# Class scores in runs of 16 queries, and both parts' maxima in one block order

## The chip, the cores and the metric

One NeuronCore of a Trainium2 chip runs the whole kernel. The metric is the device time of one execution in microseconds; lower is better. Engines are called as the profile calls them: PE (TensorE; PEld is its weight load), DVE (VectorE), ACT (ScalarE), POOL (GpSimd) and SP (SyncE, which issues DMAs).

## The reference

Input is x of 8 batches x 512 positions x 128 features. The block is a layer norm, attention with 16 heads of 64, a residual with a layer norm, a linear layer with a low-rank addition, and again a residual with a layer norm.

```python
pos = jnp.arange(seq_len); seg = pos // 64
local = seg[None, :] == seg[:, None]
diff = jnp.abs(pos[None, :] - pos[:, None])
dil = (diff > 0) & (diff % 4 == 0) & (diff <= 4 * 64)
mask = jnp.where(local | dil, 0.0, -jnp.inf)
scores = jnp.einsum('bqhd,bkhd->bhqk', q, k) * scaling + mask[None, None]
attn = jax.nn.softmax(scores, axis=-1)
out = jnp.einsum('bhqk,bkhd->bqhd', attn, v).reshape(B, S, H * Dh) @ w_o
...
x = x + layernorm(attn_out(layernorm(x)))
x = x + layernorm(x @ (W + up_aux @ lora_up @ lora_down @ down_aux).T + b)
```

So a query sees its own segment of 64 positions (the local part) and, over up to four segments, the positions of its own residue modulo 4 (the class part).

## The kernel before

**Work units.** A batch has 8 groups of two heads; 8 batches give 64 units. Everything is software-pipelined by steps: in step s each engine works on several units at fixed lags (projection LAG_Y = 5, scores LAG_S = 6, shift and exponential LAG_SHIFT = 7, attention LAG_PV = 9). The order on each engine is the program's order in its `step` function, and engines wait for each other through counting semaphores only.

**One unit.** `project` makes y for two heads into the PSUM tiles `work[0]` and `work[1]` (queries on the columns). ACT copies them to `y_sb` (L690) and rounds them to `y_hi` (L694); POOL subtracts for the remainder `y_lo` (L391). `class_scores` (L455) and `local_scores` (L462) write scores with keys on the partitions and queries on the columns into `score`, 128 x 1536: 1024 class columns in four blocks, one for each residue r, and 512 local columns. A mask product (L472) opens the class banks. Half of the local columns belong to partitions 0 to 63, half to 64 to 127.

**The softmax shift.** A query's maximum lies across partitions. DVE transposes `score` in blocks of 32 x 32 (`turn`, L797), takes the maximum of each block's rows (L802: `blk_max`, 128 x 48), moves the four groups of 32 partitions onto partitions 0 to 31 with four one-element reductions (`maxima`, L810: `quad_max`), and in `shifts` reduces class (L818) and local (L822) blocks apart into `neg_max`, because their blocks hold queries in different orders, transposes both (L826), and takes the smaller of the two (L834: `shift`, 8 x 128, f16). SP copies `shift` by a DMA (L319) into row 0 of `y_lo`, so that the third score product (`shift_class`, `shift_local`) subtracts it on PE. ACT takes the exponential (L710), rounds it to `p_hi` (L699), POOL subtracts for `p_lo` (L398). PE multiplies with the values (`attend_class` L499, `attend_local` L515), ACT copies z (L705), and `output` (L524) gives the unit's share of the result in `work[0]` and `work[1]`.

**What closes the loop.** `add_even` on DVE (L778 to L789) scales head 0's share out of `work[0]` and adds it into `att`; it stands between `maxima` and `shifts` in DVE's order. ACT scales head 1's share (L720), POOL adds it (L404). The next step's `project(py, 0)` writes `work[0]` again, so `bank_free` makes PE wait for `added`, the semaphore of `add_even`'s last instruction. PE's order in a step: mask product and first class product, then `bank_free` and `project(py, 0)` (L449 to L451), second class product, local product, `project(py, 1)`, local product, attention, the shift products, output.

**Steps of other kinds.** Of every 8 steps, one (here called new) transposes the next batch's input on `work[0]` (L554) ahead of `project`, and DVE makes the remainders `xT_lo`, `xC_lo` (L841, L843); one (called tail) runs the linear layer of a finished batch (L560, L573, L854). POOL's small work for these, `att` (L385), `x_mid` (L421), `x_out` (L432) and the reciprocal roots (L377), stands in its order ahead of the next step's `y_lo`.

Of the kernel before, what the change touches and what calls it, by code (L numbers as in the profile page):

```python
# [23 lines left out]
F16 = mybir.dt.float16  # L24
# [6 lines left out]
SEG = 64  # L31
# [63 lines left out]
def dilated_attention_lora_block(nc, x, w_q, w_k, w_v, w_o, ffn_w, ffn_b, lora_down, lora_up, down_aux, up_aux, out):  # L95
# [14 lines left out]
    with ExitStack() as ctx:  # L110
# [16 lines left out]
        mask = sb("mask", [P, P], BF16)  # L127
# [49 lines left out]
        y_hi = [sb(f"y_hi{i}", [P, HG, NP, DIL, 32], F16) for i in range(4)]  # L177
        y_lo = [sb(f"y_lo{i}", [P, HG, NP, DIL, 32], F16) for i in range(4)]
        turned = sb("turned", [P, SC])
        blk_max = sb("blk_max", [P, NBLK])  # L180
        quad_max = sb("quad_max", [32, 4, NBLK])
        neg_max = sb("neg_max", [32, 2 * P])
        neg_maxT = sb("neg_maxT", [32, 2 * P])
        shift = [sb(f"shift{i}", [HG * NP, P], F16) for i in range(2)]
# [157 lines left out]


        @block.gpsimd
        def _(pool):
# [4 lines left out]
            pool.memset(neg_max[:], 0.0)  # L350
            pool.memset(xn[:], 1.0)
# [4 lines left out]
            own = mask[:].rearrange("k (s i) -> k s i", i=SI)  # L356
            pool.affine_select(out=own, in_=own, compare_op=ALU.is_ge, fill=0.0, base=0,
                               pattern=[[-SI, N_SEG], [0, SI]], channel_multiplier=1).then_inc(const_step, 1)
# [3 lines left out]
                               pattern=[[SI, N_SEG], [0, SI]], channel_multiplier=-1).then_inc(const_step, 1)  # L362
            pool.wait_ge(const_step, 5)
            pool.affine_select(out=mask[:], in_=mask[:], compare_op=ALU.is_ge, fill=MASKED, base=SEG,
                               pattern=[[1, P]], channel_multiplier=-1).then_inc(const_step, 1)
            pool.wait_ge(const_step, 6)
            pool.affine_select(out=mask[:], in_=mask[:], compare_op=ALU.is_ge, fill=MASKED, base=SEG,
                               pattern=[[-1, P]], channel_multiplier=1).then_inc(const_ready, 1)
# [10 lines left out]
            def step(i, s):  # L379
# [7 lines left out]
                if p.valid(TOTAL):  # L387

                    wait_step(pool, y_hi_ready, p, 1, 1)
                    wait_step(pool, shifted, p, 1, -3)  # L390
                    pool.tensor_tensor(y_lo[p.s % 4][:].rearrange("d h p r x -> d (h p r x)"), y_sb[p.s % 2][:].rearrange("d h n -> d (h n)"),  # L391
                                       y_hi[p.s % 4][:].rearrange("d h p r x -> d (h p r x)"), ALU.subtract).then_inc(y_lo_ready, 1)
# [49 lines left out]
        def _(pe):  # L442
            pe.wait_ge(const_ready, 1)

            def project(p, h):

                head = h * PAIRS_W + p.g
                xh, xl = (t[p.par][:].rearrange("d r (p x) -> d p r x", x=32) for t in (xC_hi, xC_lo))
                pe.matmul(work[h][:], g_hi[:, head, :], xh, start=True, stop=False)  # L449
                pe.matmul(work[h][:], g_lo[:, head, :], xh, start=False, stop=False)  # L450
                pe.matmul(work[h][:], g_hi[:, head, :], xl, start=False, stop=True).then_inc(y_done, 1)  # L451

            def class_scores(p, xC, y, end):
                for r in range(DIL):
                    pe.matmul(score[p.s % 2][:, r * HG * P:(r + 1) * HG * P], xC[p.par][:, r, :],  # L455
                              y[p.s % 4][:, :, :, r, :].rearrange("d h p x -> d (h p) x"), start=False, stop=end and r % 2 == 1, skip_group_check=True)

            def local_scores(p, xT, y, first, end):
                to = score[p.s % 2][:, CLS:SC].rearrange("k (h p t) -> k h p t", h=HG, p=NP)
                for pr in range(NP):  # L460
                    for half in range(2):
                        last = pe.matmul(to[half * SEG:(half + 1) * SEG, :, pr, :], xT[p.par][:, (2 * pr + half) * SEG:(2 * pr + half + 1) * SEG],  # L462
                                         y[p.s % 4][:, :, pr, :, half * SI:(half + 1) * SI],
# [3 lines left out]
            def scores_begin(p):  # L467
# [199 lines left out]
        def _(act):  # L667
            def step(i, s):
# [15 lines left out]
                if py.valid(TOTAL):  # L684
# [9 lines left out]
                    act.activation(y_hi[py.s % 4][:].rearrange("d h p r x -> d (h p r x)"), y_sb[py.s % 2][:].rearrange("d h n -> d (h n)"), ACT.Copy).then_inc(y_hi_ready, 1)  # L694
# [60 lines left out]
        def _(dve):  # L755
# [37 lines left out]
            def turn(p):  # L793
# [7 lines left out]
                wait_step(dve, quad_max_ready, p, 4, 0)  # L801
                dve.tensor_reduce(blk_max[:], turned[:].rearrange("q (b k) -> q b k", k=32), AX_X, ALU.max).then_inc(blk_max_ready, 1)  # L802

            def maxima(p):
# [3 lines left out]
                wait_step(dve, neg_max_ready, p, 2, 0)  # L808
                for kq in range(4):
                    dve.tensor_reduce(quad_max[:, kq, :], blk_max[32 * kq:32 * kq + 32, :].unsqueeze(2), AX_X, ALU.max).then_inc(quad_max_ready, 1)  # L810

            def shifts(p):

                wait_step(dve, quad_max_ready, p, 4, 4)
                wait_step(dve, neg_maxT_ready, p, 1, 0)
                cls = quad_max[:, :, 0:CLS // 32].rearrange("q k (r b) -> q r b k", r=DIL)
                to = neg_max[:, 0:P].rearrange("q (r b) -> q r b", r=DIL)[:, :, 0:HG * NP]
                dve.tensor_reduce(to, cls, AX_X, ALU.max, negate=True).then_inc(neg_max_ready, 1)  # L818
                loc = quad_max[:, :, CLS // 32:NBLK].rearrange("q (s k) (b t) -> q s t b k", s=2, t=2)
                to = neg_max[:, P:2 * P].rearrange("q (s t b) -> q s t b", s=2, t=2)[:, :, :, 0:HG * NP]  # L820
                for half in range(2):
                    last = dve.tensor_reduce(to[:, half], loc[:, half], AX_X, ALU.max, negate=True)  # L822
                last.then_inc(neg_max_ready, 1)
                wait_step(dve, neg_max_ready, p, 2, 2)
                wait_step(dve, shift_ready, p, 1, 0)
                dve.transpose(neg_maxT[:], neg_max[:]).then_inc(neg_maxT_ready, 1)  # L826
                wait_step(dve, neg_maxT_ready, p, 1, 1)
# [3 lines left out]
                rows = HG * NP  # L831
                of_class = neg_maxT[0:rows, 0:P].rearrange("q (r s i) -> q r s i", r=DIL, s=2)
                of_local = neg_maxT[0:rows, P:2 * P].rearrange("q (s r i) -> q r s i", r=DIL, s=2)
                dve.tensor_tensor(shift[p.s % 2][:].rearrange("q (r s i) -> q r s i", r=DIL, s=2), of_class, of_local, ALU.min).then_inc(shift_ready, 1)  # L834
# [101 lines left out]
            dve.memset(vo[0:1, :, 0:1], 1.0).then_inc(dve_setup, 1)  # L936
# [25 lines left out]
```

## Time and profile before

| | |
|---|---|
| median of 3 runs | 696.86 us (696.86 to 697.78) |
| the profiled execution | 697.42 us, of which the span from first to last instruction is 695.7 us |
| granted TensorE clock, mean over the span | 0.954 |
| busy share of the span | PE 89%, DVE 82%, POOL 72%, ACT 69% |
| the chain that ended last | PE 51%, DVE 29%, issue 8%, ACT 8% |

A matmul's duration in the trace includes its passage through the array, and matmuls overlap; what a group of them costs is read from the start of the first to the start of what follows. "idle before" in brackets names what an engine had waited for.

### The profile page before, as it was taken

To read this page: it belongs to the slowest core of one execution; us is meant where nothing else is said; L and a number is where in the kernel's file an instruction comes from. 1 tells how busy PE (TensorE), PEld (TensorE's weight loads), DVE (VectorE), ACT (ScalarE), POOL (GpSimd) and SP (SyncE) were. 2 spreads that over 40 slices of the span, in tenths; PEclk is the share of its full clock that TensorE was granted. 3 is DMA by queue.
4 is the path that set the end of the run, shared out by engine and by line. 5 is a ranking of instruction groups with operands and counts; after the bars stand their busy time and mean duration, and the time that the engine had idled before them with its cause. 6 is when DMAs were issued, how large, how long until landed. Compare 5 with 4: busy or idle time off the path is not lost.

```text
span 695.7 us, 21519 instructions
## 1 busy us (share of the span) xinstructions
PE 616.3 (89%) x8677; PEld 452.3 (65%) x8677; DVE 567.8 (82%) x1531; ACT 477.2 (69%) x740; POOL 503.2 (72%) x297
## 2 busy tenths in 40 slices
PE   3775999999999989998999999998999899997731
PEld 1743667777677767776777767776777677776631
DVE  1537797799989998999989998999899998899343
ACT  1044678887778877887788787887788678886520
POOL 2023677888788787887888878878788788886352
PEclk9759999999999999999999999999999999999785
DMA  5000000001001000100001100100010000000000
GB/s 159 1 0 17 2 17 3 2 18 32 3 2 33 24 11 3 32 18 17 2 2 34 32 4 2 33 21 14 2 33 18 17 3 2 18 17 3 2 31 15
DMA packets 14199, 12.14 MB, mean 17 GB/s; under 512 B 2223, under 2 KB 11668, under 8 KB 14100
## 3 DMA queue, kind: packets, MB, share of 16 engines
q1 hardware_dynamic: 13632, 10.62, 5.0%
q8 instruction: 68, 1.11, 0.7%
q14 instruction: 31, 0.25, 0.1%
q10 hardware_dynamic: 468, 0.15, 0.1%
HBM read 6.44 MB, written 2.10 MB: 12 GB/s over the span
## 4 chain that ended last, share of the span: by engine, by line
PE 51%; DVE 29%; issue 8%; ACT 8%; POOL 2%; DMA 1%; ACTq 0%; POOLq 0%; DVEq 0%
PE work L524 11%; PE score L455 7%; DVE blk_max L802 6%; DVE turned L797 6%; PE work L499 6%; PE score L462 5%; PE work L449 4%; PE work L515 4%; PE score L472 3%; PE work L451 3%; PE work L450 3%; DVE quad_max L810 2%; ACT p_hi L699 2%; DVE att L789 2%; PE work L573 2%
## 5 line engine op out<-in xcount | busy, mean ns | idle before, releaser
L398 POOL TENSOR_TENSOR p_lo<-p,p_hi 128x1536 f16<-128x1536 f32 x64 | 198.8, 3106 | 0.9 <-ACT p_hi L699 0.9
L391 POOL TENSOR_TENSOR y_lo<-y_sb,y_hi 128x1024 f16<-128x1024 f32 x64 | 136.6, 2135 | 60.8 <-ACT y_hi L694 60.7
L690 ACT ACTIVATE y_sb<-work 128x512 f32<-128x512 f32 x128 | 76.4, 597 | 91.6 <-PE work L451 88.3
L797 DVE STREAM_TRANSPOSE turned<-score 128x1536 f32<-128x1536 f32 x64 | 113.3, 1770 | 27.4 <-PE score L462 27.4
L524 PE MATMUL work<-vo,z_sb 128*128 128x128 f32 x1024 | 131.3, 281 | 3.5 <-ACT z_sb L705 3.5
L524 PEld LDWEIGHTS work<-vo,z_sb 128*128 128x128 f32 x1024 | 119.1, 191 | 10.6 <-ACT z_sb L705 5.6
L802 DVE TENSOR_REDUCE blk_max<-turned 128x48 f32<-128x1536 f32 x64 | 112.2, 1753 | 2.2
L404 POOL TENSOR_TENSOR att_odd<-att_odd,u_sb 128x512 f32<-128x512 f32 x56 | 81.6, 1457 | 29.8 <-ACT u_sb L720 29.7
L710 ACT ACTIVATE p<-score,g_max 128x1536 f32<-128x1536 f32 x64 | 98.6, 1541 | 2.5 <-PE score L462 2.4
L720 ACT ACTIVATE u_sb<-work,rden 128x128 f32<-128x128 f32 x224 | 63.8, 368 | 49.7 <-DVE rden L785 49.7
L699 ACT ACTIVATE p_hi<-p 128x1536 f16<-128x1536 f32 x64 | 94.0, 1468 | 0.0
L705 ACT ACTIVATE z_sb<-work 128x512 f32<-128x512 f32 x128 | 68.5, 583 | 10.7 <-PE work L499 6.4
L694 ACT ACTIVATE y_hi<-y_sb 128x1024 f16<-128x1024 f32 x64 | 67.6, 1057 | 2.0
L789 DVE SCALAR_TENSOR_TENSOR att<-work,rden,att 128x128 f32<-128x128 f32 x224 | 66.6, 339 | 2.0
L449 PE MATMUL work<-xC_hi,g_hi 128*128 128x512 f16 x128 | 50.8, 397 | 8.2 <-DVE xC_lo L843 5.7
L810 DVE TENSOR_REDUCE quad_max<-blk_max 32x48 f32<-32x48 f32 x256 | 49.1, 192 | 8.1
L499 PE MATMUL work<-p_hi,xv_hi 128*128 128x128 f16 x512 | 51.1, 223 | 3.4 <-POOL p_lo L398 1.9
L450 PE MATMUL work<-xC_hi,g_lo 128*128 128x512 f16 x128 | 50.0, 391 | 0.0
L451 PE MATMUL work<-xC_lo,g_hi 128*128 128x512 f16 x128 | 50.0, 391 | 0.0
L499 PE MATMUL work<-p_lo,xv_hi 128*128 128x128 f16 x512 | 50.0, 220 | 0.0
L499 PE MATMUL work<-p_hi,xv_lo 128*128 128x128 f16 x512 | 50.0, 220 | 0.0
L472 PE MATMUL score<-mask,ident_b 128*128 128x512 bf16 x128 | 39.6, 392 | 8.3 <-ACT p L710 5.0
(138 smaller groups left out, 1111.4 us busy)
## 6 DMA issues: line engine op xcount, KB each, us to landing
x_in<-_attn_hidden_states_dram SPq DMA_DIRECT2D x8, 256.0 KB, 3.0
xn<-xn SPq DMA_DIRECT2D x32, 64.0 KB, 2.3
x_res<-_attn_hidden_states_dram SPq DMA_DIRECT2D x8, 256.0 KB, 2.6
out_dram<-x_out SPq DMA_DIRECT2D x8, 256.0 KB, 2.1
y_lo<-shift SPq DMA_DIRECT2D x64, 2.0 KB
wq_sb<-in_L_attn_w_q_dram SPq DMA_DIRECT2D x1, 512.0 KB, 4.8
wk_sb<-in_L_attn_w_k_dram SPq DMA_DIRECT2D x1, 512.0 KB, 5.8
wv_sb<-in_L_attn_w_v_dram SPq DMA_DIRECT2D x1, 512.0 KB, 7.2
```

The lines of the kernel that those rows point to most:

```text
L391: pool.tensor_tensor(y_lo[p.s % 4][:].rearrange("d h p r x -> d (h p r x)"), y_sb[p.s % 2][:].rearrange("d h n -> d (h n)"), y_hi[p.s % 4] ...
L398: pool.tensor_tensor(p_lo[p.s % 4][:], p32[p.s % 2][:], p_hi[p.s % 4][:], ALU.subtract).then_inc(p_ready, 1)
L404: pool.tensor_tensor(att_odd[p.par][:], att_odd[p.par][:], u_sb[p.s % 2][:], ALU.add).then_inc(added_odd, 1)
L449: pe.matmul(work[h][:], g_hi[:, head, :], xh, start=True, stop=False)
L499: last = pe.matmul(z[h][:, r, :], xv[p.par][:, r, :], pr[p.s % 4][:, col:col + P], start=h == first and n == 0 and r == 0, stop=h != first ...
L524: last = pe.matmul(work[h][:, r * P:(r + 1) * P], z_sb[p.s % 2][h][:, r * P:(r + 1) * P], vo[:, h * PAIRS_W + p.g, :], start=True, stop=True)
L690: act.activation(y_sb[py.s % 2][:, h, :], work[h][:], ACT.Copy).then_inc(y_copied, 1)
L699: act.activation(p_hi[ph.s % 4][:], p32[ph.s % 2][:], ACT.Copy).then_inc(p_hi_ready, 1)
L710: act.activation(p32[pm.s % 2][:], score[pm.s % 2][:], ACT.Exp, scale=exp_scale).then_inc(exp_ready, 1)
L789: last = dve.scalar_tensor_tensor(att[p.par][:, r, :], u[:, r, :], rden[0][:, r:r + 1], att[p.par][:, r, :], ALU.mult, ALU.add)
L797: dve.transpose(turned[:], score[p.s % 2][:]).then_inc(turned_ready, 1)
L802: dve.tensor_reduce(blk_max[:], turned[:].rearrange("q (b k) -> q b k", k=32), AX_X, ALU.max).then_inc(blk_max_ready, 1)
```

## The change

Queries within a class block are put in runs of 16 (one segment's queries of one residue), with two residues r taking turns, so that a block of 32 class columns holds one segment's queries of two residues, as a block of 32 local columns does. The y tiles, the projections' moving operands, the mask, the class products' output, and the class columns that `attend_class` reads follow that order. The two parts' maxima then lie in one order and are combined block by block, ahead of one transpose of 32 x 32. The shift has the opposite sign; row 0 of the inputs is -1 in place of 1.

```diff
-        y_hi = [sb(f"y_hi{i}", [P, HG, NP, DIL, 32], F16) for i in range(4)]
+        y_hi = [sb(f"y_hi{i}", [P, HG, N_SEG, DIL, SI], F16) for i in range(4)]
...
-        shift = [sb(f"shift{i}", [HG * NP, P], F16) for i in range(2)]
+        moved = sb("moved", [P, NBLK])
+        seg_max = [sb(f"seg_max{i}", [32, NBLK]) for i in range(2)]
+        cls_max = sb("cls_max", [32, DIL // 2, HG, NP, 2])
+        q_max = sb("q_max", [32, HG, NP, 2, DIL // 2], F16)
+        shift = [sb(f"shift{i}", [32, 32], F16) for i in range(2)]
...
-                    row = y_lo[p.s % 4][0:1, :, :, :, :].rearrange("o h p r x -> o (h p) (r x)")
+                    row = y_lo[p.s % 4][0:1, :, :, :, :].rearrange("o h g (t r) i -> o (h g t) (r i)", r=2)
                     sp.dma_start(row, shift[p.s % 2][:]).then_inc(shift_placed[p.s % 2], 16)
...
             def class_scores(p, xC, y, end):
                 for r in range(DIL):
-                    pe.matmul(score[p.s % 2][:, r * HG * P:(r + 1) * HG * P], xC[p.par][:, r, :],
-                              y[p.s % 4][:, :, :, r, :].rearrange("d h p x -> d (h p) x"), ...)
+                    half = score[p.s % 2][:, r // 2 * 512:(r // 2 + 1) * 512].rearrange("k (g r i) -> k g r i", r=2, i=SI)
+                    pe.matmul(half[:, :, r % 2, :], xC[p.par][:, r, :],
+                              y[p.s % 4][:, :, :, r, :].rearrange("d h g i -> d (h g) i"), ...)
...
             def maxima(p):
                 wait_step(dve, blk_max_ready, p, 1, 1)
-                wait_step(dve, neg_max_ready, p, 2, 0)
-                for kq in range(4):
-                    dve.tensor_reduce(quad_max[:, kq, :], blk_max[32 * kq:32 * kq + 32, :].unsqueeze(2), AX_X, ALU.max).then_inc(quad_max_ready, 1)
+                wait_step(dve, seg_max_ready, p, 2, 0)
+                dve.tensor_reduce(moved[0:32, :], blk_max[32:64, :].unsqueeze(2), AX_X, ALU.max).then_inc(moved_ready, 1)
+                dve.tensor_reduce(moved[64:96, :], blk_max[96:128, :].unsqueeze(2), AX_X, ALU.max).then_inc(moved_ready, 1)
+                wait_step(dve, q_max_ready, p, 2, 0)
+                for half in range(2):
+                    wait_step(dve, moved_ready, p, 2, half + 1)
+                    dve.tensor_tensor(seg_max[half][:], blk_max[64 * half:64 * half + 32, :], moved[64 * half:64 * half + 32, :],
+                                      ALU.max).then_inc(seg_max_ready, 1)
...
             def shifts(p):
-                wait_step(dve, quad_max_ready, p, 4, 4)
-                wait_step(dve, neg_maxT_ready, p, 1, 0)
...
-                dve.tensor_reduce(to, cls, AX_X, ALU.max, negate=True).then_inc(neg_max_ready, 1)
...
-                    last = dve.tensor_reduce(to[:, half], loc[:, half], AX_X, ALU.max, negate=True)
...
-                dve.transpose(neg_maxT[:], neg_max[:]).then_inc(neg_maxT_ready, 1)
+                wait_step(dve, seg_max_ready, p, 2, 2)
+                dve.tensor_tensor(cls_max[:].rearrange("x t h p s -> x (t h p s)"), seg_max[0][:, 0:CLS // 32], seg_max[1][:, 0:CLS // 32],
+                                  ALU.max).then_inc(cls_max_ready, 1)
+                wait_step(dve, cls_max_ready, p, 1, 1)
+                wait_step(dve, shift_ready, p, 1, 0)
+                for half in range(2):
+                    loc = seg_max[half][:, CLS // 32:NBLK].rearrange("x (h p t) -> x h p t", h=HG, t=2)
+                    dve.tensor_tensor(q_max[:, :, :, half, :], cls_max[:, :, :, :, half].rearrange("x t h p -> x h p t"), loc,
+                                      ALU.max).then_inc(q_max_ready, 1)
+                wait_step(dve, q_max_ready, p, 2, 2)
                 wait_step(dve, y_lo_ready, p, 1, 1)
                 wait(dve, shift_placed[p.s % 2], p, 16 * (PAIR // 2), 16 * (p.s // 2))
-                dve.tensor_tensor(shift[p.s % 2][:].rearrange("q (r s i) -> q r s i", r=DIL, s=2), of_class, of_local, ALU.min).then_inc(shift_ready, 1)
+                dve.transpose(shift[p.s % 2][:], q_max[:].rearrange("x h p s t -> x (h p s t)")).then_inc(shift_ready, 1)
...
-            dve.memset(vo[0:1, :, 0:1], 1.0).then_inc(dve_setup, 1)
+            dve.memset(vo[0:1, :, 0:1], -1.0).then_inc(dve_setup, 1)
```

In the set-up POOL no longer clears `neg_max`, and builds a mask of 128 x 256 in place of 128 x 128.

## Rows read from the trace of the kernel before

**Rows 1.** The page, part 1: busy time, share of the span and instructions of each engine

```profile
PE 616.3 (89%) x8677; PEld 452.3 (65%) x8677; DVE 567.8 (82%) x1531; ACT 477.2 (69%) x740; POOL 503.2 (72%) x297
```

**Rows 2.** The timeline, 334 to 354 us: start, length, engine, line, instructions, idle before

```profile
334.08 0.38 PE L449 MATMUL work<-xC_hi,g_hi 128*128 128x512 f16 x1
...
336.35 0.41 PE L462 MATMUL score<-y_hi,xT_lo 128*64 128x128 f16 x8
...
337.15 1.76 DVE L797 STREAM_TRANSPOSE turned<-score 128x1536 f32<-128x1536 f32 x1
...
340.31 3.11 POOL L398 TENSOR_TENSOR p_lo<-p,p_hi 128x1536 f16<-128x1536 f32 x1
...
340.73 0.86 DVE L810 TENSOR_REDUCE quad_max<-blk_max 32x48 f32<-32x48 f32 x4
341.52 0.16 DVE L778 RECIPROCAL rden<-work 128x4 f32<-128x4 f32 x1
...
341.98 0.60 PE L472 MATMUL score<-mask,ident_b 128*128 128x512 bf16 x2
...
342.97 0.66 PE L560 MATMUL work<-ident,hid 128*128 128x128 f32 x4
...
351.22 3.11 POOL L398 TENSOR_TENSOR p_lo<-p,p_hi 128x1536 f16<-128x1536 f32 x1
```

**Rows 3.** The timeline, 321 to 334 us: a new step and the next step's start

```profile
323.45 0.35 DVE L818 TENSOR_REDUCE neg_max<-quad_max 32x32 f32<-32x128 f32 x1
323.59 0.66 PE L554 MATMUL work<-ident,xn 128*128 128x128 f32 x4 [1.00 <-DVE att L789]
...
324.51 0.28 DVE L834 TENSOR_TENSOR shift<-neg_maxT 8x128 f16<-8x128 f32 x1
...
331.62 3.12 POOL L398 TENSOR_TENSOR p_lo<-p,p_hi 128x1536 f16<-128x1536 f32 x1
...
333.20 0.60 PE L472 MATMUL score<-mask,ident_b 128*128 128x512 bf16 x2
```

**Rows 4.** The view by lines: busy us and mean ns of one, idle before

```profile
L810 DVE TENSOR_REDUCE quad_max<-blk_max 32x48 f32<-32x48 f32 x256 | 49.1, 192 | 8.1
```

**Rows 5.** The tile shift: ns min/median/max of its writer; who waited for its DMA

```profile
L834 DVE TENSOR_TENSOR shift<-neg_maxT x64: 278/279/1280, 56.7 to 645.9; 8x128 f16<-8x128 f32 x64
...
  PE score L455: 3.2, 2
```

**Rows 6.** The timeline, 300 to 322 us

```profile
303.20 3.11 POOL L398 TENSOR_TENSOR p_lo<-p,p_hi 128x1536 f16<-128x1536 f32 x1
...
305.49 0.96 DVE L834 TENSOR_TENSOR shift<-neg_maxT 8x128 f16<-8x128 f32 x1
...
317.92 1.27 POOL L421 TENSOR_TENSOR x_mid<-a_ln,x_res 128x512 f32<-128x512 f32 x1 [1.96 <-DVE a_ln L769]
```

**Rows 7.** The timeline near 80 us and 632 us: ends of the steady stretch

```profile
79.45 3.11 POOL L398 TENSOR_TENSOR p_lo<-p,p_hi 128x1536 f16<-128x1536 f32 x1
...
81.98 0.38 PE L449 MATMUL work<-xC_hi,g_hi 128*128 128x512 f16 x1
...
632.75 0.32 DVE L789 SCALAR_TENSOR_TENSOR att<-work,rden,att 128x128 f32<-128x128 f32 x1
```

**Rows 8.** The chain that ended last, 300 to 345 us: start, us, what

```profile
333.80 0.44 PE score L455 x4
...
337.54 0.46 PE work L515 x24
```

**Rows 9.** Stretches: from:to, length, busy us (instructions) of PE, PEld, DVE, ACT, POOL, granted clock

```profile
640.50:645.00 4.50, 0.00 (x0) 0.00 (x0) 4.30 (x13) 0.25 (x1) 0.00 (x0) 0.97 0.00 0
645.00:654.90 9.90, 8.35 (x88) 6.73 (x88) 1.82 (x6) 3.56 (x8) 4.45 (x2) 0.50 0.01 2
662.80:664.70 1.90, 0.01 (x1) 0.01 (x1) 1.90 (x5) 1.14 (x4) 1.90 (x2) 1.00 0.00 0
664.70:668.00 3.30, 3.23 (x78) 2.87 (x79) 1.76 (x4) 1.19 (x2) 2.43 (x2) 1.00 0.02 5
```

More of the change, by code:

```diff
@@ L126, in dilated_attention_lora_block @@
         ident_b = sb("ident_b", [P, P], BF16)
-        mask = sb("mask", [P, P], BF16)
+        mask = sb("mask", [P, 2 * P], BF16)
         ones_row = sb("ones_row", [1, P])
@@ L354, in _ @@
                                pattern=[[-1, P]], channel_multiplier=1).then_inc(const_step, 1)
-            own = mask[:].rearrange("k (s i) -> k s i", i=SI)
+            own = mask[:].rearrange("k (s i) -> k s i", i=2 * SI)
             pool.affine_select(out=own, in_=own, compare_op=ALU.is_ge, fill=0.0, base=0,
-                               pattern=[[-SI, N_SEG], [0, SI]], channel_multiplier=1).then_inc(const_step, 1)
+                               pattern=[[-SI, N_SEG], [0, 2 * SI]], channel_multiplier=1).then_inc(const_step, 1)
             pool.wait_ge(const_step, 4)
@@ L361, in _ @@
             pool.affine_select(out=own, in_=own, compare_op=ALU.is_ge, fill=0.0, base=SI - 1,
-                               pattern=[[SI, N_SEG], [0, SI]], channel_multiplier=-1).then_inc(const_step, 1)
+                               pattern=[[SI, N_SEG], [0, 2 * SI]], channel_multiplier=-1).then_inc(const_step, 1)
             pool.wait_ge(const_step, 5)
-            pool.affine_select(out=mask[:], in_=mask[:], compare_op=ALU.is_ge, fill=MASKED, base=SEG,
-                               pattern=[[1, P]], channel_multiplier=-1).then_inc(const_step, 1)
+            each = mask[:].rearrange("k (s r i) -> k s r i", r=2, i=SI)
+            pool.affine_select(out=each, in_=each, compare_op=ALU.is_ge, fill=MASKED, base=SEG,
+                               pattern=[[SI, N_SEG], [0, 2], [1, SI]], channel_multiplier=-1).then_inc(const_step, 1)
             pool.wait_ge(const_step, 6)
-            pool.affine_select(out=mask[:], in_=mask[:], compare_op=ALU.is_ge, fill=MASKED, base=SEG,
-                               pattern=[[-1, P]], channel_multiplier=1).then_inc(const_ready, 1)
+            pool.affine_select(out=each, in_=each, compare_op=ALU.is_ge, fill=MASKED, base=SEG,
+                               pattern=[[-SI, N_SEG], [0, 2], [-1, SI]], channel_multiplier=1).then_inc(const_ready, 1)
             def rsqrt(var, rstd, mv, ready, var_sem, rstd_sem, p):
@@ L390, in step @@
                     wait_step(pool, shifted, p, 1, -3)
-                    pool.tensor_tensor(y_lo[p.s % 4][:].rearrange("d h p r x -> d (h p r x)"), y_sb[p.s % 2][:].rearrange("d h n -> d (h n)"),
-                                       y_hi[p.s % 4][:].rearrange("d h p r x -> d (h p r x)"), ALU.subtract).then_inc(y_lo_ready, 1)
+                    pool.tensor_tensor(y_lo[p.s % 4][:].rearrange("d h g r i -> d (h g r i)"), y_sb[p.s % 2][:].rearrange("d h n -> d (h n)"),
+                                       y_hi[p.s % 4][:].rearrange("d h g r i -> d (h g r i)"), ALU.subtract).then_inc(y_lo_ready, 1)
                 p = Pos(i, s, LAG_SHIFT + 1)
@@ L454, in class_scores @@
                 for r in range(DIL):
-                    pe.matmul(score[p.s % 2][:, r * HG * P:(r + 1) * HG * P], xC[p.par][:, r, :],
-                              y[p.s % 4][:, :, :, r, :].rearrange("d h p x -> d (h p) x"), start=False, stop=end and r % 2 == 1, skip_group_check=True)
+                    half = score[p.s % 2][:, r // 2 * 512:(r // 2 + 1) * 512].rearrange("k (g r i) -> k g r i", r=2, i=SI)
+                    pe.matmul(half[:, :, r % 2, :], xC[p.par][:, r, :],
+                              y[p.s % 4][:, :, :, r, :].rearrange("d h g i -> d (h g) i"), start=False, stop=end and r % 2 == 1, skip_group_check=True)
             def local_scores(p, xT, y, first, end):
@@ L472, in scores_begin @@
                     pe.matmul(score[p.s % 2][:, bank * 512:bank * 512 + 512], ident_b[:],
-                              mask[:].unsqueeze(1).to_broadcast([P, 4, P]), start=True, stop=False, skip_group_check=True)
+                              mask[:].unsqueeze(1).to_broadcast([P, HG, 2 * P]), start=True, stop=False, skip_group_check=True)
                 class_scores(p, xC_hi, y_hi, False)
@@ L693, in step @@
                     wait_step(act, shifted, py, 1, -3)
-                    act.activation(y_hi[py.s % 4][:].rearrange("d h p r x -> d (h p r x)"), y_sb[py.s % 2][:].rearrange("d h n -> d (h n)"), ACT.Copy).then_inc(y_hi_ready, 1)
+                    act.activation(y_hi[py.s % 4][:].rearrange("d h g r i -> d (h g r i)"), y_sb[py.s % 2][:].rearrange("d h n -> d (h n)"), ACT.Copy).then_inc(y_hi_ready, 1)
                 if ph.valid(TOTAL):
```

37 lines of the change are left out of this document (12 added, 25 removed).

## The prediction

> **What bounds the kernel now.** The page first: PE is busy 89% of the span, DVE 82%, POOL 72% [rows 1]. Three engines that full mean that an average names no bound; one step has to be read. In the timeline of a plain step PE's mask products start at 333.20 and the next ones at 341.98 [rows 2, 3]: 8.78 us with no wait in PE's row, and most steps have this length. So PE sets the pace, and DVE's work counts only where PE waits for it. The one place is `bank_free`: `project(py, 0)` may write `work[0]` when `add_even` has read it. The timeline of a new step shows it waiting: the transposes at 323.59 sat idle for 1.00 us until DVE's att [rows 3]. In a plain step there is little to spare: `rden` starts at 341.52 and PE's next use of the bank at 342.97 [rows 2].
>
> So I read the loop from one use of `work[0]` to the next, and call its start A. In the plain step A = 334.08 (L449). POOL makes `y_lo` as soon as ACT's `y_hi` is there, and behind it `p_lo` runs from 340.31 to 343.42 [rows 2]: from A + 6.23 to A + 9.34. DVE's four L810 start at 340.73, 3.58 us after `turned`. There DVE was a little late: the last score product ends at 336.76 (336.35 + 0.41), A + 2.7, and `turned` starts at A + 3.07; a DVE that isn't late has L810 at about A + 6.3 [rows 2]. `rden` to PE's next A takes 1.45 us [rows 2]. That is A + 6.3 + 0.86 + 1.4, or 8.6 us: under 8.78, and the loop hides behind PE.
>
> **The change part by part.**
>
> *In `maxima`*, ahead of `add_even`: four reductions go, 0.86 us together, each 0.19 us [rows 2, 4]. Two like them come (0.44 us), and two tensor_tensor of 32 x 48. Alone such a one costs between 0.19 us (the reduction of 48 columns) and 0.28 us (L834's 128 columns) [rows 4, 5]; with 48 columns I take 0.2. Left alone, `maxima` stays at about 0.85 us, within 0.1.
>
> *In `shifts`*, behind `add_even`: the stretch from L818 to the end of L834 goes, 323.45 to 324.79, 1.34 us [rows 3]. In its place come three tensor_tensor of 32 and 16 columns (0.15 to 0.28 us each, about 0.18 as the smaller of L810's size) and one transpose of 32 x 32, some 0.75 us with gaps, 0.6 to 1.1 at the ends. DVE saves about 0.6 us per step. It pays only where PE waits for DVE.
>
> *What the new instructions wait for* decides the case. L834 is the one DVE instruction in this stage that takes two tensors from SBUF. Alone it lasts 0.28 us, but up to 1.28 [rows 5]. The long ones (eight of 64) are those that begin while POOL is in the middle of `p_lo`: the one at 305.49 lasts 0.96 us and ends at 306.45, 0.14 us after the `p_lo` that began at 303.20 and ended at 306.31 [rows 6]. The reductions of L810 read one tensor, run beside `p_lo` as at 340.73, and keep a mean of 192 ns [rows 2, 4]. So a DVE instruction with two SBUF inputs waits until POOL's is over. Today one is exposed, at the end of `shifts`, where `p_lo` is mostly over. The change makes five, and puts two of them into `maxima`: after the two moves, at about A + 6.3 + 0.44 = A + 6.75, while `p_lo` has run since A + 6.23. They miss its start by half a microsecond and sit behind it until A + 9.34. `add_even` is queued behind them on DVE, and PE's `bank_free` and ACT's L720 wait for that.
>
> The narrowest reading of rows 5 and 6 is that only an instruction like L834 (8 partitions, f16 out) waits; then the pair in `maxima` runs on, and the change gains. The Trainium skill (SBUF — State Buffer, section Who interferes with whom) says that any DVE instruction with two SBUF inputs contends with a GpSimd instruction that reads SBUF, and that a reduction never does. By it all five wait and the sum is the one below, near 837 us; by the narrow reading it is the gain of the first rival, near 689 us. The free reductions and the held L834 agree with the page; no row shows a 32-partition one.
>
> *The new loop.* The first of the pair ends 0.14 us after `p_lo`, the second some 0.16 later, `rden` starts 0.07 ahead of that (as 341.52 against 341.59) and PE 1.45 after it [rows 2, 6]: A + 9.34 + 0.14 + 0.16 - 0.07 + 1.45 = A + 11.02. Plain step 11.02 in place of 8.78. PE's stall moves the next y, and with it the next `p_lo`, by as much, so the pair meets `p_lo` again each step: the loop is now through PE's first projections, ACT, `y_lo`, `p_lo`, the pair and `add_even`. New step: A = 323.59, `p_lo` ends at 334.74 [rows 3], 11.15 + 1.68 = 12.83. Tail step: A = 342.97, `p_lo` ends at 354.33 [rows 2], 11.36 + 1.68 = 13.04. POOL's batch work ahead of `y_lo` now counts too: `x_mid` holds `y_lo` back by its 1.27 us [rows 6], `att` with the root by some 0.7 and `x_out` by some 0.4 (estimates from operations as long as `x_mid`, part of which fit into the stretched step): 2.4 us per batch, 0 to 4 at the ends.
>
> *The sum.* In the steady stretch the profile has 59 loops, from A = 81.98 to 633.12 (att's end at 633.07 and the issue) [rows 7]: 551.1 us. After: 46 plain x 11.02 = 506.9, 7 new x 12.83 = 89.8, 6 tail x 13.04 = 78.2, batch work 6 x 2.4 = 14.4: 689.3, so +138.2. Ahead of it the pair first waits behind the `p_lo` of 79.45: A = 82.56 + 1.68 = 84.24, +2.3. The first unit's shift, on the path while the pipeline fills, comes 0.6 us earlier; the drain after 633 has no projection to stall: 0. The profiled execution took 697.42 (span 695.7 and 1.7 around it); it is 0.6 above the median of 696.86, which I leave. 697.4 + 138.2 + 2.3 - 0.6 = 837.3.
>
> *The rest*, at nothing. The shift's DMA has 32 rows of 64 bytes in place of 8 of 256; its landing has made PE wait twice in 64, 3.2 us in all, while the pipeline drains [rows 5], and in the new loop it has a microsecond more room. Were it late each step, it would cost its lateness x 59. It keeps its place in SP's order. POOL's set-up works on twice the mask, while PE waits for the first weights; without that cover under 1 us. The sign costs nothing.
>
> **The rivals.**
>
> *Faster: the pair doesn't wait.* It does so if the narrow reading holds, or if it comes into a gap of POOL; the point that decides is A + 6.23, `p_lo`'s start. Then DVE is 0.6 us shorter per step, and PE's waits for `att` go: 1.00 us in each new step [rows 3] and about 0.25 in the steps around it, 1.25 x 6.5 = 8 us, and 0.6 at the start: 689 us. For it: the margin is only half a microsecond. Against it: a late DVE lies deeper in `p_lo`, and a stalled PE moves both alike.
>
> *The clock falls.* PE would idle 2.2 us per step. Behind 640.5 to 645.0, in which PE did nothing, its clock was 0.50 (1.2 GHz) over the next 9.9 us; behind 1.90 us of idling, to 664.7, it was 1.00 (2.4 GHz) [rows 9]. 2.2 lies between. At half clock the projections between A and `y_hi` double, 2.2 us more in a loop; in one step of four that is 59 / 4 x 2.2 = 32 us: 869; in every second 902.
>
> *Strided PSUM writes are slow.* The class products write runs of 16 columns with gaps. `attend_local` already does so: 24 products of 64 columns in 0.46 us [rows 8], no slower per column than the class products' 4 x 256 in 0.44. If these doubled, 0.44 us of them lies between A and `project(py, 1)`: 59 x 0.44 = 26 us on top, 863; without the pair's wait PE's step would be 3 x 0.44 longer, 689 + 78 = 767. The Trainium skill (PSUM — Partial Sum Buffer, section Specifications (TRN2)) says that any non-contiguous pattern slows matmuls significantly. Rows 8 speak against it for runs of 16.
>
> *Part of it.* The pair waits in some steps only, as where POOL is late by its batch work: 700 to 800. *Nothing:* the saving is hidden behind PE and no wait comes: 697.
>
> **How the numbers follow.** Chances: the pair waits at full clock 0.63, the same with the clock falling in some steps 0.16, strided writes slow beside the wait 0.04, part of it 0.06, faster 0.09, nothing 0.02. The predicted time is the first's, 837. Its own range, from the batch work (0 to 4 us per batch) and 0.2 us per loop either way, is 810 to 860. The range of 8 in 10 takes in most of the clock's cases: 790 to 890. Faster by over 0.2% 0.09, within 0.2% (what a measurement of this kernel can't tell from no change) 0.02, slower 0.89.
>
> **What would show it.** Right: the pair's first instruction lasts 2 to 3 us and ends about 0.14 us after a `p_lo` in nearly every step; the second is short; PE's wait for att ahead of L449 grows from nothing to about 2.2 us in plain steps; the distance of mask products is near 11 us; L810's successors keep 0.19 us; class products still take 0.44 for four. Wrong: a pair of 0.2 us each beside a running `p_lo` (then the time is near 689); a clock row of 0.5 in the steady stretch; class products over 0.5.

## The result and the profile after

| | before | after |
|---|---|---|
| median of 6 runs | 697.0 us (695.21 to 699.09) | 843.17 us (839.95 to 845.25) |
| the profiled execution | 697.42 us, span 695.7 us | 845.25 us, span 843.5 us |
| granted TensorE clock, mean over the span | 0.954 | 0.915 |

After to before is 1.209, with an interval of 1.2054 to 1.2125. The prediction was 837.0 us, 790 to 890.

The page of the kernel after, parts 1 and 2 (in the last line, the granted clock in tenths in 40 slices):

```profile
PE 657.1 (78%) x8677; PEld 466.7 (55%) x8677; DVE 674.8 (80%) x1467; ACT 478.3 (57%) x740; POOL 496.4 (59%) x296
...
PEclk9677999999999999999999999999999999999895
```

Against [rows 1], PE does the same 8677 instructions in a span that is 148 us longer; DVE has 64 instructions fewer and is busy for 107 us more. Where that time sits, the view by lines of the kernel after says:

```profile
L818 DVE TENSOR_TENSOR seg_max<-blk_max,moved 32x48 f32<-32x48 f32 x128 | 182.9, 1429 | 4.0
...
L451 PE MATMUL work<-xC_hi,g_hi 128*128 128x512 f16 x128 | 57.0, 445 | 92.9 <-DVE att L793 73.3 <-DVE att L791 17.0 <-ACT vo L754 1.3
...
L814 DVE TENSOR_REDUCE moved<-blk_max 32x48 f32<-32x48 f32 x64 | 12.6, 197 | 2.0
L813 DVE TENSOR_REDUCE moved<-blk_max 32x48 f32<-32x48 f32 x64 | 12.2, 191 | 2.2
```

The 128 instructions of the pair take 1429 ns each, with the same elements as the two reductions ahead of them, which take 191 and 197 ns. PE's first projection waits 90.3 us for att (73.3 + 17.0), where the same wait in the kernel before was 0.3 us.

One plain step in the timeline of the kernel after, with the starts A of other steps around it:

```profile
304.10 3.33 DVE L818 TENSOR_TENSOR seg_max<-blk_max,moved 32x48 f32<-32x48 f32 x2
304.27 3.10 POOL L400 TENSOR_TENSOR p_lo<-p,p_hi 128x1536 f16<-128x1536 f32 x1
...
319.83 0.66 PE L564 MATMUL work<-ident,hid 128*128 128x128 f32 x4 [2.07 <-DVE att L793]
...
333.91 0.39 PE L451 MATMUL work<-xC_hi,g_hi 128*128 128x512 f16 x1 [1.84 <-DVE att L793]
...
344.93 0.61 PE L451 MATMUL work<-xC_hi,g_hi 128*128 128x512 f16 x1 [2.07 <-DVE att L793]
...
357.49 0.39 PE L451 MATMUL work<-xC_hi,g_hi 128*128 128x512 f16 x1 [2.07 <-DVE att L793]
...
369.45 0.39 PE L451 MATMUL work<-xC_hi,g_hi 128*128 128x512 f16 x1 [1.59 <-DVE att L791]
...
375.70 3.11 POOL L400 TENSOR_TENSOR p_lo<-p,p_hi 128x1536 f16<-128x1536 f32 x1
...
376.02 0.20 DVE L814 TENSOR_REDUCE moved<-blk_max 32x48 f32<-32x48 f32 x1
376.25 2.85 DVE L818 TENSOR_TENSOR seg_max<-blk_max,moved 32x48 f32<-32x48 f32 x2
...
379.03 0.16 DVE L782 RECIPROCAL rden<-work 128x4 f32<-128x4 f32 x1
...
380.34 0.17 DVE L824 TENSOR_TENSOR cls_max<-seg_max 32x32 f32<-32x32 f32 x1
...
380.48 0.39 PE L451 MATMUL work<-xC_hi,g_hi 128*128 128x512 f16 x1 [2.07 <-DVE att L793]
...
380.82 0.20 DVE L836 STREAM_TRANSPOSE shift<-q_max 32x32 f16<-32x32 f16 x1
```

`p_lo` runs from 375.70 to 378.81. The reduction at 376.02 runs beside it; the pair begins at 376.25 and ends at 379.10, 0.29 us after `p_lo`. `rden` follows, and PE has waited 2.07 us when it goes on at 380.48. From A to A this step lasts 380.48 - 369.45 = 11.03 us, against 8.78 in [rows 2, 3].

In 44 of the 64 pairs it is as here: the first waits over 2 us and the second takes 0.20. In 17 the first ends just as `p_lo` begins, and the second waits for all of it, about 3.0 us, as at 304.10; such a pair ends 0.06 us after `p_lo`.

Not every step has this length. From 344.93 to 357.49 it is 12.56 us, and from the tail step's A to the next, 319.83 to 333.91, 14.08. In the first of these the projection's own instruction took 0.61 us in place of 0.39. The clock around it, in stretches of the kernel after (columns as in [rows 9]):

```profile
340.00:344.90 4.90, 2.86 (x22) 2.26 (x22) 4.74 (x12) 1.99 (x3) 3.26 (x2) 1.00 0.00 0
344.90:348.30 3.40, 3.37 (x17) 1.54 (x18) 2.46 (x8) 1.50 (x5) 2.25 (x2) 0.50 0.01 1
...
358.60:362.00 3.40, 3.40 (x29) 1.81 (x28) 1.22 (x7) 1.51 (x3) 3.23 (x4) 0.50 0.01 1
```

Behind some of the stalls, though not behind the one at 380.48, the clock falls to 0.50 (1.2 GHz) while PE works without a gap. That happens 23 times in the steady stretch; in the kernel before it does not happen there at all.

### The profile page after: what moved, and what is told of

Read it like the earlier page. It is cut to its first block, busy times and chain, and to the rows that moved or that the text cites. A ratio compares the mean times of both kernels' runs of the same rounds, so it can differ in the third digit from the quotient of the medians.

```text
span 843.5 us, 21454 instructions
## 1 busy us (share of the span) xinstructions
PE 657.1 (78%) x8677; PEld 466.7 (55%) x8677; DVE 674.8 (80%) x1467; ACT 478.3 (57%) x740; POOL 496.4 (59%) x296
## 3 DMA queue, kind: packets, MB, share of 16 engines
q8 instruction: 68, 1.11, 0.5%
## 4 chain that ended last, share of the span: by engine, by line
DVE 50%; PE 24%; issue 19%; ACT 3%; POOL 1%; DMA 1%; ACTq 0%; DVEq 0%; POOLq 0%
DVE turned L801 13%; DVE blk_max L806 13%; DVE seg_max L818 8%; DVE att L793 5%; PE score L465 5%; PE work L451 4%; PE score L458 3%; PE work L452 3%; PE work L453 3%; PE work L577 2%; DVE moved L814 2%; DVE moved L813 1%; DVE xn L877 1%; ACT u_sb L724 1%; DVE t_stats L763 1%
## 5 line engine op out<-in xcount | busy, mean ns | idle before, releaser
L818 DVE TENSOR_TENSOR seg_max<-blk_max,moved 32x48 f32<-32x48 f32 x128 | 182.9, 1429 | 4.0
L801 DVE STREAM_TRANSPOSE turned<-score 128x1536 f32<-128x1536 f32 x64 | 113.7, 1777 | 60.6 <-PE score L465 60.6
L406 POOL TENSOR_TENSOR att_odd<-att_odd,u_sb 128x512 f32<-128x512 f32 x56 | 73.8, 1318 | 147.3 <-ACT u_sb L724 147.3
L451 PE MATMUL work<-xC_hi,g_hi 128*128 128x512 f16 x128 | 57.0, 445 | 92.9 <-DVE att L793 73.3
L451 PEld LDWEIGHTS work<-xC_hi,g_hi 128*128 128x128 f16 x128 | 13.0, 101 | 119.9 <-DVE att L793 83.8
L502 PE MATMUL work<-p_hi,xv_hi 128*128 128x128 f16 x512 | 52.8, 228 | 4.2 <-POOL p_lo L400 1.9
L452 PE MATMUL work<-xC_hi,g_lo 128*128 128x512 f16 x128 | 55.9, 437 | 0.0
L453 PE MATMUL work<-xC_lo,g_hi 128*128 128x512 f16 x128 | 54.9, 429 | 0.0
```

The source lines that it names most:

```text
L502: last = pe.matmul(z[h][:, r, :].rearrange("d (g i) -> d g i", i=SI), xv[p.par][:, r, :], pr[p.s % 4][:, col:col + 2 * P].rearrange("k (g ...
L801: dve.transpose(turned[:], score[p.s % 2][:]).then_inc(turned_ready, 1)
L818: dve.tensor_tensor(seg_max[half][:], blk_max[64 * half:64 * half + 32, :], moved[64 * half:64 * half + 32, :], ALU.max).then_inc(seg_max_ ...
```

## The experiments

**The theories.** Mine: a DVE instruction with two inputs in SBUF waits for POOL's `p_lo`, whatever its shape, and through `add_even` the wait becomes PE's; reductions do not wait. First rival: the new layout (class products in runs of 16, the shift's 32 short rows) costs the time, and the pair's long times are a consequence. Second rival: it is the pair's place ahead of `add_even` alone, and the waits in `shifts` are covered. Beside these stood the clock: how much of the time it takes.

**The pair as reductions.** The two moves write beside their partners, and a reduction over two neighbours takes the place of each tensor_tensor of the pair; `shifts` stays.

```diff
-        blk_max = sb("blk_max", [P, NBLK])
-        moved = sb("moved", [P, NBLK])
+        blk_max = sb("blk_max", [P, NBLK, 2])
...
-                dve.tensor_reduce(moved[0:32, :], blk_max[32:64, :].unsqueeze(2), AX_X, ALU.max).then_inc(moved_ready, 1)
+                dve.tensor_reduce(blk_max[0:32, :, 1], blk_max[32:64, :, 0:1], AX_X, ALU.max).then_inc(moved_ready, 1)
...
-                    dve.tensor_tensor(seg_max[half][:], blk_max[64 * half:64 * half + 32, :], moved[64 * half:64 * half + 32, :],
-                                      ALU.max).then_inc(seg_max_ready, 1)
+                    dve.tensor_reduce(seg_max[half][:], blk_max[64 * half:64 * half + 32, :, :], AX_X, ALU.max).then_inc(seg_max_ready, 1)
```

> The changed kernel, but the two tensor_tensor in maxima (seg_max) are replaced by two tensor_reduce: blk_max becomes 128 x 48 x 2, the moves write its second half, and each reduction reads one tensor of 32 x 48 x 2. Everything else of the change stays, the interleaved layout too; the result is the same. Theory (the pair waits behind POOL's p_lo because it has two SBUF inputs): the reductions take about 0.25 us each beside a running p_lo, PE's wait for att goes from 2 us to nothing in plain steps, steps are 8.8 us again, time 685 to 692, about 1% under the kernel before. Rival (interleaved writes or reads of runs of 16 are slow on PE): stays at 765 or above. Rival (the longer chain of small DVE instructions itself is slow): above 720.

Measured: 701.88 us (700.5 to 703.48), against 697.38 for the kernel before on the same chip, 1.0065 (1.0043 to 1.0087). The timeline of this kernel, one step:

```profile
312.74 3.12 POOL L399 TENSOR_TENSOR p_lo<-p,p_hi 128x1536 f16<-128x1536 f32 x1
...
313.12 0.51 DVE L817 TENSOR_REDUCE seg_max<-blk_max 32x48 f32<-32x96 f32 x2
...
314.87 1.02 DVE L822 TENSOR_TENSOR cls_max<-seg_max 32x32 f32<-32x32 f32 x1
...
315.93 1.33 DVE L828 TENSOR_TENSOR q_max<-cls_max,seg_max 32x16 f16<-32x16 f32 x2
315.97 1.26 POOL L405 TENSOR_TENSOR att_odd<-att_odd,u_sb 128x512 f32<-128x512 f32 x1
```

The pair now runs beside `p_lo`, 241 ns each, and 141 us of the change's 146 are gone with the layout left as it was: the first rival falls. But the time missed the expected stretch by some 10 us. The wait has moved on: `cls_max` sits behind `p_lo` (945 ns in the mean, where it was 170), and then `q_max` behind `att_odd`. This tells in two steps of each batch, in which DVE has the batch's work as well. The rows shown are from the end of the first of them: its A is at 305.52 and the next ones at 315.01 and 325.39, 9.49 and 10.38 us, where the same two steps of the kernel before took 8.92 and 9.96. The waits in `shifts` are not covered, and the second rival is wrong in this half.

**All of them as reductions.** On top of that, the class maximum, a copy of the local ones beside it, and their maximum are reductions as well.

```diff
...
+        seg_max = sb("seg_max", [32, NBLK, 2])
+        both = sb("both", [32, HG, NP, 2, DIL // 2, 2])
...
-                dve.tensor_tensor(cls_max[:].rearrange("x t h p s -> x (t h p s)"), seg_max[0][:, 0:CLS // 32], seg_max[1][:, 0:CLS // 32],
-                                  ALU.max).then_inc(cls_max_ready, 1)
...
+                dve.tensor_reduce(both[:].rearrange("x h p s t c -> x t (h p) s c")[:, :, :, :, 0],
+                                  seg_max[:, 0:CLS // 32, :].rearrange("x (t b s) k -> x t b s k", t=2, s=2), AX_X, ALU.max).then_inc(cls_max_ready, 1)
+                dve.tensor_reduce(both[:].rearrange("x h p s t c -> x (h p) s (t c)")[:, :, :, 1:4:2],
+                                  seg_max[:, CLS // 32:NBLK, :].rearrange("x (b t) k -> x b k t", t=2).unsqueeze(4), AX_X, ALU.max).then_inc(cls_max_ready, 1)
...
-                    dve.tensor_tensor(q_max[:, :, :, half, :], cls_max[:, :, :, :, half].rearrange("x t h p -> x h p t"), loc,
-                                      ALU.max).then_inc(q_max_ready, 1)
...
+                dve.tensor_reduce(q_max[:].rearrange("x h p s t -> x (h p s t)"), both[:].rearrange("x h p s t c -> x (h p s t) c"),
+                                  AX_X, ALU.max).then_inc(q_max_ready, 1)
```

> As the run before, and the three tensor_tensor in shifts are replaced by three tensor_reduce too, so that no instruction of the stage has two SBUF inputs. Theory: in shifts the three tensor_tensor begin at the end of add_even, in plain steps while p_lo has 0.5 us or so to go, which DVE can afford; so the same time as the run before within 2 us, or up to 3 us less, and no instruction of shifts over 0.4 us. If the waits of shifts matter as those of maxima do, this one is over 5 us faster than the run before.

Measured: 690.32 us (689.24 to 690.9), 11.6 under the experiment above and 0.99 (0.9878 to 0.9922) of the kernel before: faster than both kernels. The forecast of at most 3 us missed; what came is its other branch, that the waits of `shifts` matter too. Its timeline, a plain step:

```profile
308.25 3.10 POOL L399 TENSOR_TENSOR p_lo<-p,p_hi 128x1536 f16<-128x1536 f32 x1
...
308.80 0.51 DVE L817 TENSOR_REDUCE seg_max<-blk_max 32x48 f32<-32x96 f32 x2
...
309.91 0.60 PE L474 MATMUL score<-mask,ident_b 128*128 128x512 bf16 x2
...
310.55 0.20 DVE L823 TENSOR_REDUCE both<-seg_max 32x32 f32<-32x64 f32 x1
...
318.69 0.61 PE L474 MATMUL score<-mask,ident_b 128*128 128x512 bf16 x2
```

None of the seven reductions waits while `p_lo` runs to 311.35 (none takes over 0.25 us in any of the 64 units), and the mask products are 8.78 us apart. The two steps with DVE's batch work take 8.78 and 9.38 us here, 1.7 us less per batch than in the experiment above; over six batches that is some 10 of the 11.6 us. So the idea of the change pays, by about 1%, if it is written with instructions that don't wait for POOL.

**Order alone.** The pair stays as tensor_tensor and goes behind `add_even`, to the head of `shifts`.

```diff
                 dve.tensor_reduce(moved[64:96, :], blk_max[96:128, :].unsqueeze(2), AX_X, ALU.max).then_inc(moved_ready, 1)
+
+            def shifts(p):
+
                 wait_step(dve, q_max_ready, p, 2, 0)
                 for half in range(2):
...
                     dve.tensor_tensor(seg_max[half][:], blk_max[64 * half:64 * half + 32, :], moved[64 * half:64 * half + 32, :],
                                       ALU.max).then_inc(seg_max_ready, 1)
-
-            def shifts(p):
-
                 wait_step(dve, seg_max_ready, p, 2, 2)
```

> The changed kernel with its five tensor_tensor as they are, but the pair (seg_max) is issued at the start of shifts, behind add_even, in place of at the end of maxima: an edit of order alone. Theory: the pair still waits for p_lo in plain steps, up to 1 us, but nothing that PE waits for is queued behind it; PE's wait for att goes, time 685 to 700. Rival (layout): 765 or above. Rival (what costs is DVE's time spent waiting, wherever it stands): over 720.

Measured: 743.94 us (741.76 to 749.62), 1.0677 (1.0643 to 1.071). The forecast of 685 to 700 missed, and the rival above 720 came true: about 100 us are back, but 54 are left over the kernel with reductions. One step in this kernel's timeline:

```profile
337.60 3.09 POOL L400 TENSOR_TENSOR p_lo<-p,p_hi 128x1536 f16<-128x1536 f32 x1
...
339.48 2.50 DVE L821 TENSOR_TENSOR seg_max<-blk_max,moved 32x48 f32<-32x48 f32 x2
...
340.66 1.26 POOL L406 TENSOR_TENSOR att_odd<-att_odd,u_sb 128x512 f32<-128x512 f32 x1
...
342.51 0.20 DVE L836 STREAM_TRANSPOSE shift<-q_max 32x32 f16<-32x32 f16 x1
```

And a row of its view by lines, with what PE waited for at the end:

```profile
L458 PE MATMUL score<-y_lo,xC_hi 128*128 128x256 f16 x256 | 40.0, 280 | 43.7 <-DMA y_lo<-shift 43.7
```

The pair's first waits for `p_lo`, to 340.69; by then `add_even` has run, so that POOL has `att_odd` ready and goes ahead of the second, to 341.92. The shift comes late, and PE waits for its DMA: 43.7 us, in 39 places, where the kernel before had 3.2 in two [rows 5]. That is some 41 of the 54 us. The wait for POOL has become a wait for the shift.

**One instruction, by itself.** To the kernel before, at the end of `maxima`, one instruction is added whose result nobody reads: in one kernel a tensor_tensor of 32 x 48, in the other a reduction of the same 32 x 48.

```diff
...
                     dve.tensor_reduce(quad_max[:, kq, :], blk_max[32 * kq:32 * kq + 32, :].unsqueeze(2), AX_X, ALU.max).then_inc(quad_max_ready, 1)
+                dve.tensor_tensor(extra[:], blk_max[0:32, :], blk_max[0:32, :], ALU.max).then_inc(extra_ready, 1)
...
+                dve.tensor_reduce(extra[:], blk_max[0:32, :].unsqueeze(2), AX_X, ALU.max).then_inc(extra_ready, 1)
```

> The kernel before with one added instruction: at the end of maxima, behind the four L810, one tensor_tensor of 32 x 48 with both inputs from blk_max into a tile that nobody reads. Theory: it begins 7.2 us after PE's use of the bank, in the middle of p_lo, waits for its end, and puts the same stall on PE as the pair does less the pair's second instruction: plain steps 10.9 us, time 825 to 845. Rival (only the instruction's own 0.2 us counts): 697 to 705.

> The control of the run with one added tensor_tensor: the kernel before with one tensor_reduce of 32 x 48 (one input from SBUF) added at the same place, its output read by nobody. Theory (two SBUF inputs are what waits): 0.2 us of DVE per step and no wait; DVE's lateness in the steps with batch work grows a little, time 697 to 705. Rival (any further instruction between maxima and add_even breaks the loop): near 805, as the tensor_tensor.

Measured, one run each: 804.71 us with the tensor_tensor, 704.29 us with the reduction; the kernel before took 697.38 and 697.24 beside them. The added instruction in the view by lines of the kernel with the tensor_tensor:

```profile
L814 DVE TENSOR_TENSOR extra<-blk_max 32x48 f32<-32x48 f32 x64 | 113.7, 1777 | 2.0
```

Two of its 64 in that kernel's timeline:

```profile
338.16 3.10 POOL L400 TENSOR_TENSOR p_lo<-p,p_hi 128x1536 f16<-128x1536 f32 x1
339.16 2.16 DVE L814 TENSOR_TENSOR extra<-blk_max 32x48 f32<-32x48 f32 x1
...
349.94 0.20 DVE L814 TENSOR_TENSOR extra<-blk_max 32x48 f32<-32x48 f32 x1
349.99 3.13 POOL L400 TENSOR_TENSOR p_lo<-p,p_hi 128x1536 f16<-128x1536 f32 x1
```

And the view by lines of the kernel with the reduction:

```profile
L814 DVE TENSOR_REDUCE extra<-blk_max 32x48 f32<-32x48 f32 x64 | 12.2, 191 | 2.0
```

Same place, same elements, none of the change's layout: 107 us for the instruction with two inputs, 7 for the one with one. This shows the cause. Two tensor inputs alone do not make an instruction wait. In the kernel before, `att` (a scalar_tensor_tensor) reads two, one of them from PSUM, and runs beside the `p_lo` of 340.31 [rows 2]:

```profile
341.72 0.87 DVE L789 SCALAR_TENSOR_TENSOR att<-work,rden,att 128x128 f32<-128x128 f32 x3
```

Of its 224 there, 212 lie wholly inside a `p_lo`; they take 339 ns in the mean, and the other 12 take 340. The Trainium skill (SBUF — State Buffer, section Who interferes with whom) gives the same rule, that two SBUF inputs contend with a GpSimd instruction that reads SBUF and that a reduction never does; 1777 against 191 ns agrees. The size missed, 825 to 845 being expected: the row at 349.94 shows why. Where POOL is behind with its batch work, a single instruction gets in just ahead of `p_lo`, takes 0.20 us, and that loop stays near 8.8. In 15 of the 64 it took under 0.5 us. A pair cannot do this; its second instruction then waits for all of `p_lo`, as at 304.10 in the kernel after.

**POOL's instruction shortened.** The changed kernel with `p_lo` on 64 of 1536 columns.

```diff
...
-                    pool.tensor_tensor(p_lo[p.s % 4][:], p32[p.s % 2][:], p_hi[p.s % 4][:], ALU.subtract).then_inc(p_ready, 1)
+                    pool.tensor_tensor(p_lo[p.s % 4][:, 0:64], p32[p.s % 2][:, 0:64], p_hi[p.s % 4][:, 0:64], ALU.subtract).then_inc(p_ready, 1)
```

> The changed kernel with POOL's p_lo shortened from 1536 columns to 64; the other columns stay zero, so the remainder of the probabilities is left out. The five tensor_tensor stay as they are. Theory: nothing holds the pair any more when it comes (y_lo ended half a microsecond earlier), both take 0.2 us, steps are 8.8 us, time 685 to 700; a few waits behind y_lo or att_odd stay. Rival (the pair is slow by itself, or the layout): above 800.

Measured, one run: 682.76 us, 2 us under the expected stretch. By lines:

```profile
L820 DVE TENSOR_TENSOR seg_max<-blk_max,moved 32x48 f32<-32x48 f32 x128 | 31.2, 244 | 4.0
...
L402 POOL TENSOR_TENSOR p_lo<-p,p_hi 128x64 f16<-128x64 f32 x64 | 19.6, 307 | 0.6 <-ACT p_hi L705 0.6
```

With `p_lo` at 307 ns the pair's instruction takes 244. The whole layout of the change stands in this kernel, and its plain steps take 8.78 us as in the kernel before: the class products in runs of 16 cost nothing that can be seen. That it is 7.6 us under the kernel with reductions says nothing of the layout, as POOL has 2.8 us less to do per unit.

**The stall filled.** Six products with a zero weight, 512 columns each, into banks whose sums they don't change, ahead of PE's wait for att; beside it the changed kernel once more, on the same chip.

```diff
...
                     scores_begin(ps)
+                    if prev.valid(TOTAL):
+                        for n in range(6):
+                            bank = n % 2
+                            pe.matmul(score[ps.s % 2][:, bank * 512:bank * 512 + 512], zero_b[:],
+                                      mask[:].unsqueeze(1).to_broadcast([P, HG, 2 * P]), start=False, stop=False, skip_group_check=True)
```

> The changed kernel with more work: six products of 512 columns with a zero weight, added to the class scores between the first class product and the wait for att, 6 x 0.21 = 1.28 us per step inside PE's stall of 2.2 us; they add zero. Theory (in some steps PE's idling lets its clock fall, which makes the projections on the loop slow): the clock stays at 1.00 through the steady stretch and the kernel is faster by what the half-clock steps cost, 5 to 15 us under the changed kernel, 828 to 838. Rival (the clock costs nothing on the loop): 843 to 850. Rival (the added products lengthen the loop): over 870.

> The changed kernel as it is, beside the filled one on the same chip: 840 to 846, with some twenty stretches of half clock in the steady part.

Measured: 823.3 us (821.85 to 824.34) with the stall filled, 838.56 us (836.76 to 840.75) without. Both are somewhat under what was expected, and the 15.3 us between them just over it. The filled kernel's timeline, PE's first use of `work[0]` in seven steps:

```profile
312.38 0.66 PE L571 MATMUL work<-ident,hid 128*128 128x128 f32 x4 [0.77 <-DVE att L800]
...
325.17 0.39 PE L453 MATMUL work<-xC_hi,g_hi 128*128 128x512 f16 x1 [0.54 <-DVE att L800]
...
336.20 0.39 PE L453 MATMUL work<-xC_hi,g_hi 128*128 128x512 f16 x1 [0.77 <-DVE att L800]
...
347.22 0.39 PE L453 MATMUL work<-xC_hi,g_hi 128*128 128x512 f16 x1 [0.77 <-DVE att L800]
...
358.66 0.39 PE L453 MATMUL work<-xC_hi,g_hi 128*128 128x512 f16 x1 [1.20 <-DVE att L798]
...
369.68 0.39 PE L453 MATMUL work<-xC_hi,g_hi 128*128 128x512 f16 x1 [0.77 <-DVE att L800]
...
381.45 0.66 PE L565 MATMUL work<-ident,xn 128*128 128x128 f32 x4 [1.52 <-DVE att L800]
```

The granted clock in part 2 of its page:

```profile
PEclk9678999999999999999999999999999999999895
```

PE waits 0.77 us in place of 2.07, the loop is no shorter for that (11.02 from 336.20 to 347.22), and in the steady stretch the clock never falls; in the changed kernel beside it, it fell 21 times. Where the clock did not fall, the steps of the two have one length (11.02 for a plain step, 12.79 for a tail step), so the added products cost the loop nothing. 15.3 us is then what the falling clock costs the changed kernel on this chip. The useful by-product is the loop at full clock: tail 12.79 (312.38 to 325.17), plain 11.02, two steps a batch with POOL's batch work at 11.44 (347.22 to 358.66) and 11.77 (369.68 to 381.45).

## Why the prediction was right and wrong

The sum was 837.3 against 845.25 of the profiled execution. The 7.95 us are three misses, of both signs: the steady stretch 11.9 longer (701.2 for 689.3), its start 0.65 later (84.33 for 83.68), the drain behind it 4.6 shorter (58.0 for 62.6).

*What the new instructions wait for* held, and it carried the case: the pair ends 0.29 us after `p_lo`, as 0.14 + 0.16 had it; the plain loop at full clock is 11.02 (24 of 46 between 11.01 and 11.03). How a pair shares the wait did not hold in nearly every step, as forecast, but in 44 of 64. The single tensor_tensor shows the rule without the rest.

*The small costs* held: the moves 191 and 197 ns, the new stretch in `shifts` 0.68 us (380.34 to 381.02) for 0.75.

*The new loop's* other terms were too large. At full clock (the filled kernel) a new step is 12.81 for 12.83, a tail step 12.79 for 13.04, and POOL's batch work 0.42 + 0.75, some 1.2 us per batch for 2.4. Together they make the steady stretch 680.3 there, 9.0 under the sum.

*The clock* is the step that failed. The prediction kept it out of the sum, as a rival at 0.16 with 2.2 us in each fourth step, 32 us, and took full clock at 0.63. It had named a clock row of 0.5 in the steady stretch as a sign of being wrong, and that sign came. The clock fell in 23 of 59 steps, all six tail steps among them (14.08 to 14.35), at less than half the price: 701.2 - 680.3 is 20.9 us in the profiled executions (from two chips), near 0.9 us each, and 15.3 by the medians on one chip. That 837 lies within 1% of 843 is therefore partly luck: terms too large by 9 us and a drain by 4.6 stood against a clock that was left out.

*The drain* was put at nothing because it has no projection to stall. It has a DVE instruction, `hid`, that met two of POOL's instructions before and only one after. In the timeline of the kernel before:

```profile
634.25 5.01 DVE L769 TENSOR_SCALAR hid<-x_mid,t_mv,t_rstd 128x128 f32<-128x128 f32 x4
```

And in the timeline of the kernel after, there and at its last use, where POOL does nothing beside it:

```profile
786.00 2.02 DVE L773 TENSOR_SCALAR hid<-x_mid,t_mv,t_rstd 128x128 f32<-128x128 f32 x4
...
829.86 1.11 DVE L773 TENSOR_SCALAR hid<-x_mid,t_mv,t_rstd 128x128 f32<-128x128 f32 x4 [1.52 <-POOL t_rstd L379]
```

Before, two of its four instructions ended with POOL's: the first (1.38 us) with `att_odd` (to 635.55), the second (3.19 us) with `p_lo` (to 638.67). After, only the fourth did (1.28 us), with `att_odd` (to 787.93). That is 3.0 of the 4.6 us. The stretch at half clock that follows is shorter too: 795.5 to 802.2 after, 644.8 to 654.9 before (granted clock 0.50 in both). That the rest comes from this was not tried.

*The rivals.* Strided writes: four class products take 0.44 us in the chain of the kernel after, as in [rows 8], so the rival is out.

```profile
309.63 0.44 PE score L458 x4
```

The Trainium skill (PSUM — Partial Sum Buffer, section Specifications (TRN2)) has any non-contiguous pattern slow matmuls significantly; 0.44 for four before and after does not show it for runs of 16, and here the measurement decides. The faster case was priced at 689 for a pair that doesn't wait; that needs more: with the pair alone freed it is 701.88, with all five freed 690.32. The step that failed there took DVE's 0.6 us as saved and overlooked that three of the five wait in `shifts`, where DVE has no room in two steps per batch. The shift's DMA at nothing held in the changed loop (PE waited for it twice, 2.8 us in all), and the order experiment showed what it costs without its cover: 43.7 us.

## What to carry to other kernels

Before a DVE instruction with two SBUF inputs is put on a loop's path, look at what POOL is doing at that moment: its price is the rest of POOL's instruction, here 1.4 to 1.8 us in the mean for 0.2 us of work. A maximum of two tiles can be had without the wait by writing them side by side and reducing over the pair. A stall that is put into a PE-bound loop is priced twice: its own length, and what the clock may lose behind it, as it did here.

## What was not expected of the hardware

- A waiting DVE instruction gets in between two POOL instructions, but only one of a pair: in 10 of 64 pairs the first took 0.2 to 0.3 us and the second about 3.0, as in the 3.33 us at 304.10.
- `hid`, a tensor_scalar with one large input, took 5.01 us beside `att_odd` and `p_lo`, 2.02 beside `att_odd` alone, and 1.11 with no POOL instruction beside it; so it is not only two-tensor instructions that meet POOL. This was read from the traces and not tried.
- The clock fell behind stalls of 2.07 us with PE busy 2.86 of 4.90 us, but not behind each (380.48); which of them it follows was not settled. Products that compute nothing kept it up and won 15.3 us.
